# A transformer layer with retention and modulation: W1's and W2's loads in another order, b2's row later, the second gate's rows at step 13

### What is the reference?

```python
mod = (_silu(L0_c) @ L0_wmod).reshape(8, 6, 1, -1)
sa, ca, ga, sb, cb, gb = (mod[:, i] for i in range(6))
ga = (2 * (ga >= 0) - 1) * jnp.maximum(jnp.abs(ga), 0.25)   # gb likewise
h = _layernorm(x) * (1 + ca) + sa
x = x + ga * attn(h)      # retention: q, k, v per head (8 x 128), decay, group norm, silu(h @ W_G) * Y @ W_O
h = _layernorm(x) * (1 + cb) + sb
hidden = h @ W1 + b1                                        # 1024 -> 4096
q = hidden + quantum_phase * (w_imag * sin(theta + hidden * 0.1)) * 0.1
x = x + gb * (relu(q) @ W2 + b2)                            # 4096 -> 1024
```

### Which lines change?

Steps are those of the first block's W1. GpSimd's queue issues four blocks of W1's first quarter before the last four rows of gb's columns and the other four between them, instead of all behind them. W1's fourth quarter is issued without a wait for a step between its blocks. W2's quarters are issued in the order 1, 0, 2, 3 (counted from 0) instead of 0, 1, 2, 3: quarter 1 from step 2 and quarter 0 from step 10 with a step between blocks, quarters 2 and 3 without. b2's row stands behind quarter 2 instead of quarter 0. The matmuls and the copy of the second gate move from step 9 to step 13, and VectorE's clamp of its column from step 4 to step 9.

```diff
--- before.py
+++ after.py
@@ -127,7 +127,7 @@
             order += [("q", 8 * t + s), ("k", 8 * t + s), ("wo", t - 1, s)]
     narrow = len(order)
     for fk in range(32):
-        if fk == 9:
+        if fk == 13:
             order += [("gb_row", 0), ("gb_row", 1)]
         order.append(("w1", 0, fk))
         if 10 <= fk < 18:
@@ -646,35 +646,35 @@
                 for k in range(2, 4):
                     summed("cb", k + 2)
                     row_load("gb", k)
+                wait_full(gpsimd, ("vg", 3, 7))
+                for dk in range(4):
+                    w1_block(0, dk)
                 for k in range(4, 8):
                     summed("gb", k - 4)
                     row_load("gb", k)
-                for dk in range(8):
-                    wait_full(gpsimd, ("vg", 3, 7 + dk))
-                    w1_block(0, dk)
+                    w1_block(0, k)
                 for h in range(8):
                     wait_full(gpsimd, ("q", 24 + h))
                     for f in (2 * h % 8, 2 * h % 8 + 1):
                         w1_block(1 + h // 4, f)
+                wait_full(gpsimd, ("k", 31))
                 for h in range(8):
-                    wait_full(gpsimd, ("w1", 0, h) if h > 0 else ("k", 31))
                     w1_block(3, h)
                 gpsimd.wait_ge(s_gated, 32)
+                for f in range(8):
+                    wait_full(gpsimd, ("w1", 0, f + 2))
+                    w2_block(1, f)
                 gpsimd.wait_ge(s_cons, ITEM[("x2", 7)] + 1)
                 for f in range(8):
-                    wait_full(gpsimd, ("w1", 0, f + 8))
+                    wait_full(gpsimd, ("w1", 0, f + 10))
                     w2_block(0, f)
+                wait_full(gpsimd, ("wo", 3, 7))
+                for f in range(8):
+                    w2_block(2, f)
                 for n in (28, 29):
                     gpsimd.wait_ge(s_st[xr_of[n]], 16 * (xr_nth[n] + 1))
                 wait_copied(gpsimd, ("wo", 3, 6))
                 gpsimd.dma_start(gbb2[:, :], b2_h.to_broadcast([128, D])).then_inc(s_b2, 16)
-                for f in range(8):
-                    wait_full(gpsimd, ("w1", 0, f + 16))
-                    w2_block(1, f)
-                wait_full(gpsimd, ("wo", 3, 7))
-                for f in range(8):
-                    wait_full(gpsimd, ("w1", 0, f + 24))
-                    w2_block(2, f)
                 for f in range(8):
                     w2_block(3, f)
 
@@ -1241,7 +1241,7 @@
                         key, n = ("w1", t, fk), 32 * t + fk
                         if t == 0:
                             last_tail(fk)
-                        if t == 0 and fk == 9:
+                        if t == 0 and fk == 13:
                             gate_copy(1, gb)
                         wait_full(scalar, key)
                         if n >= 2:
@@ -1621,7 +1621,7 @@
                                              ALU.add, ALU.max).then_inc(s_act, 1)
                         if t == 0 and 10 <= fk < 18:
                             residual(3, fk - 10)
-                        if t == 0 and fk == 4:
+                        if t == 0 and fk == 9:
                             clamp_column("gb", gb_c, diag[1])
                         if t == 0 and 5 <= fk < 9:
                             ln2_normalise(1, fk - 5)
```

### Where does the old version spend its time?

One profiled execution on the slowest core, in us unless ns is written; L12 is line 12 of the kernel. 1 busy time (PEld: TensorE's weight loads), 2 busy tenths in 40 slices (PEclk: granted clock), 3 DMA queues, 4 the chain that ended last, 5 costly groups with the idle time before them and its releaser, 6 DMA issues.

```text
span 831.0 us, 13533 instructions; the slowest of 8 cores (824.1 to 831.0 us)
## 1 busy us (share of the span) xinstructions
PE 784.3 (94%) x4092; PEld 373.3 (45%) x4092; DVE 505.5 (61%) x1028; ACT 325.3 (39%) x764; POOL 104.3 (13%) x158
## 2 busy tenths in 40 slices
PE   3469999999999999999999899999999999999998
PEld 2224455555455545553444344444444444444443
DVE  5777568777758757869591157762257822477422
ACT  2956266756536635673140204331023320144000
POOL 0118375100000042121042000000000000000000
PEclk9979999999999999999999999999999999999999
DMA  8997997675556589999999742132220232200121
GB/s 260 331 315 204 271 204 210 185 211 151 128 164 186 144 218 223 199 218 163 210 157 188 122 151 68 35 81 77 76 88 1 72 97 74 64 1 1 41 80 57
DMA packets 79767, 119.02 MB, mean 143 GB/s; under 512 B 39377, under 2 KB 39633, under 8 KB 79698
## 3 DMA queue, kind: packets, MB, share of 16 engines
q1 hardware_dynamic: 61696, 75.51, 32.4%
q0 software_dynamic: 17424, 42.48, 25.2%
q10 hardware_dynamic: 578, 0.18, 0.1%
HBM read 113.95 MB, written 16.78 MB: 157 GB/s over the span
## 4 chain that ended last, share of the span: by engine, by line
PE 77%; DMA 11%; DVE 5%; issue 3%; ACT 1%; POOL 1%; DVEq 0%; SPq 0%; ACTq 0%; POOLq 0%
PE pb L970 25%; PE pb L898 23%; PE pb L773 12%; PE pb L762 7%; PE pb L873 5%; DMA w2q<-L_ffn_W 3%; DMA wvf<-L_attn_Wv 2%; DMA xres<-L_attn_X 2%; DMA row<-wmod_T 2%; DVE vmean L1405 1%; DMA slot<-wmod_T 1%; DMA cols_sb<-cols 1%; PE pb L853 1%; PE pb L837 1%; PE pb L857 1%
## 5 line engine op out<-in xcount | busy, mean ns | idle before, releaser
L898 PE MATMUL pb<-w2q,act 128*128 128x512 bf16 x1024 | 223.4, 381 | 2.7 <-DMA w2q<-L_ffn_W 2.7
L970 PE MATMUL pb<-hT,w1q 128*128 128x512 bf16 x1024 | 224.1, 379 | 1.6 <-DVE xres L1485 1.5
L1249 ACT ACTIVATE u<-pb,be_c 128x512 bf16<-128x512 f32 x128 | 87.8, 688 | 227.7 <-PE pb L970 210.4
L898 PEld LDWEIGHTS pb<-w2q,act 128*128 128x128 bf16 x1024 | 100.5, 98 | 124.9 <-issue 5.3
L970 PEld LDWEIGHTS pb<-hT,w1q 128*128 128x128 bf16 x1024 | 99.7, 98 | 122.2 <-issue 3.5
L1616 DVE SCALAR_TENSOR_TENSOR t<-u,ap_c,pb 128x512 f32<-128x512 bf16 x128 | 95.4, 745 | 36.2 <-ACT u L1249 34.8
L1644 DVE TENSOR_TENSOR t<-pb,gb 128x512 f32<-128x512 f32 x32 | 22.1, 692 | 151.4 <-PE pb L898 151.2
L1620 DVE TENSOR_SCALAR act<-t,vecs_sb 128x512 bf16<-128x512 f32 x128 | 62.4, 488 | 14.1 <-DVE t L1616 0.5
L773 PE MATMUL pb<-hT,wq 128*128 128x512 bf16 x256 | 60.5, 379 | 1.0 <-DVE qring L1426 1.0
L773 PE MATMUL pb<-hT,wk 128*128 128x512 bf16 x256 | 60.5, 379 | 0.0
L873 PE MATMUL pb<-wo,gT 128*128 128x512 bf16 x256 | 59.8, 379 | 0.2 <-DVE t L1616 0.2
(11 more groups left out here) (149 smaller groups left out, 824.1 us busy)
## 6 DMA issues: line engine op xcount, KB each, us to landing
row<-wmod_T POOLq DMA_DIRECT2D x32, 512.0 KB, 7.2
slot<-wmod_T SPq DMA_DIRECT2D x16, 512.0 KB, 15.8
xres<-L_attn_X SPq DMA_DIRECT2D x32, 256.0 KB, 6.2
x_scratch<-xres SPq DMA_DIRECT2D x32, 256.0 KB, 4.0
slot<-x_scratch SPq DMA_DIRECT2D x16, 512.0 KB, 5.3
w1q<-L_ffn_W POOLq DMA_DIRECT2D x32, 256.0 KB, 24.6
w2q<-L_ffn_W POOLq DMA_DIRECT2D x32, 256.0 KB, 17.3
xres<-x_scratch SPq DMA_DIRECT2D x32, 256.0 KB, 3.7
```

The lines of the kernel that those rows point to most:

```text
L898: mm = tensor.matmul(p[:, :], act[:, fk, c * 128:(c + 1) * 128], w2[fk // 8][:, fk % 8, half * 512:(half + 1) * 512], start=(first and fk ...
L970: mm = tensor.matmul(p[:, :], w1[q][:, dk, f * 128:(f + 1) * 128], hT0[:, dk, :], start=(dk == 0), stop=(dk == 7))
L1249: scalar.activation(u_b[n % 2][:, :], bank(key)[:, :], AF.Sin, bias=be_c[:, fk:fk + 1], scale=0.1).then_inc(s_sin, 1)
```

### How long did it take before?

| what | value |
|---|---|
| time, median of 3 runs | 840.79 us (837.32 to 888.58) |
| the profiled execution | 832.55 us |
| its span, slowest core | 831.0 us (cores 824.1 to 831.0) |
| TensorE busy | 784.3 us (94%) |
| VectorE busy | 505.5 us (61%) |
| ScalarE busy | 325.3 us (39%) |
| GpSimd busy | 104.3 us (13%) |
| HBM read and written | 113.95 MB, 16.78 MB |
| mean granted TensorE clock | 0.989 to 0.997 of full speed |

### What did the forecast say?

The prediction took TensorE (94% busy) to bound the kernel; -4 us given back, +1.5 at b2's row and +1 at the residual's loads net -1.5 us, so 839 us from 840.8, range 833 to 846.

### What happened to the run time?

The edit cost 1.5% of the run time.

The changed kernel took 848.27 us (median of 4 runs, 846.31 to 854.11) against 839.43 us of the kernel before beside it: ratio 1.0148, 95% interval 1.0109 to 1.0187. It is slower by 1.5%. Ratios here compare fast runs alone: in some runs, whatever the kernel, the cores of one die or of both show a lower granted clock and the time is longer (888.58 us, one of the four before, is taken for one by its time), so the two medians, 8.8 us apart, do not give the ratio. The profiled execution has a span of 847.2 us on its slowest core (core 0); all cores lie between 833.6 and 847.2 us, where the kernel before had 824.1 to 831.0.

The account below looks back on a forecast made before the run.

Parts of the forecast that it names:

- 4 us given back: Around the down projection: smaller waits for W2 and the second gate plus filled DMA gaps together return 4 us.
- 1.5 us lost at b2's row: Fifth bank of the down projection: TensorE waits because b2 lands late, 0 to 3 us, taken as 1.5.
- 1 us at the residual's loads: Residual loads around 410 us meet a full queue; five banks hide most, TensorE loses 1 us more.
- W1's earlier start: W1's first blocks issued earlier fill a little more transfer time, beyond some 2.4 us filled in 400 to 416 us.
- b2's row would land near 442 us: Before the down projection's fifth group: b2 lands near 412 + 14 x 2.0 + 2 = 442 us; TensorE wants the bank at 442.6.
- 30 us for what stands ahead in the queue: GpSimd's queue at 412 us: about 14 W2 blocks ahead of b2, 2.0 us each, plus 2 us.
- W2's wait: TensorE's 2.7 us wait for W2, placed before its third quarter, should vanish.
- the gate's: TensorE's 1.4 us at the second gate's rows: most goes with the gate at step 13; its matmuls stay.
- way to the other side: b2 near 450 us, residual loads slower by half: TensorE stalls 7 and 3 us against 4 back, 6 us later, 846 us.

### Why was the prediction wrong?

The forecast was no real difference, 839 us, made of 4 us given back, 1.5 us lost at b2's row and 1 us at the residual's loads. The kernel came out 1.5% slower, which is 12 us. In the changed kernel TensorE did not wait for b2's row at all, and behind the residual's additions only 0.7 to 0.9 us (0.6 to 1.9 before): the loss came from a place that the sum had at nothing.

**The main cause: W1's blocks in flight beside the DMA transposes.** The forecast booked W1's earlier start as a gain, a filled gap in the transfers. That was the step that failed. At the same moment the SyncE queue issues the four transposes that make the input of the first feed-forward block. On core 0 they were issued from 299.21 us before, W1's first block at 306.96, and a transpose landed in 6.6 us (median of the four). With four blocks issued at 295.74, 3 us ahead, it took 25.2 us; over the cores the medians went from 3.5 to 9.5 us to 18.9 to 25.2 us. ScalarE came to its modulation of that input and stood 11 to 21 us, the copy of ktm (an input of the key-value product) behind it in program order was late, and TensorE stood 9.1 to 19.5 us, once, on every core. The granted clock was 0.50 in that idle stretch, the 1.2 GHz level: eight matmuls right behind it took 3.62 us instead of 1.89. With this move alone in the kernel before, the ratio was 1.0190. With the same blocks held back until the transposes had landed, these took 4.2 us and the wait was gone. With only four blocks ahead and the other four behind the gate rows the ratio was 1.0171 and the wait 11.1 to 17.5 us. So the overlap with W1's blocks is the cause of the slow transposes and of this wait, and that is shown; by what mechanism a load holds a transpose that long is not.

The Trainium skill, "DMA: Bandwidth & Descriptors", section "Queues, rings and completion order", says that each DMA engine takes turns between the queues by the packet, and its section "Issuing engines are not separate DMA queues" that transfers of all issuing engines interleave on the same 16 engines. The trace agrees in kind, in that transposes of SyncE's queue went from 6.6 to 25.2 us on core 0 beside GpSimd's loads. The plain loads suffered far less in the same stretch: the gb rows on GpSimd's queue landed in 8.3 to 10.2 us over the cores, after 7.0 to 8.7 before.

The trace of the kernel before held the warning (core 6, SyncE's queue and a wait of ScalarE):

```profile
435.96 30.99 SPq L449 DMA_TRANSPOSE hT<-hpre  x4
...
ACT hT L1019 <- DMA hT<-hpre: 31.2, 1, 31.2
```

These are the next block's transposes, beside W2's loads. Their issue took 31 us and ScalarE waited 31.2 us; it cost nothing only since TensorE had some 55 us of down projection to do meanwhile. At 300 us it has less: in the changed kernel, core 0, TensorE had work until 330.6 us, and the last transpose landed at 348.26.

**The second cause: b2's row behind one quarter more.** The forecast said that b2's row would land near 442 us, that VectorE would empty no bank before it, and that TensorE would stand at the fifth group of the down projection for 0 to 3 us. The engine, the place and the chain were right; in the changed kernel the wait reached nobody, but with only W1's part put back it was 3.3 to 11.3 us. The landing was mis-sized: on the slowest core b2 was issued at 426.35 and VectorE had it at 454.87. The forecast's 30 us for what stands ahead in the queue was about right (28.3 measured); its start, 412 us, was not. It left out that b2's issue also waits for two stores of the residual: the wait stood in the trace before, 14.1 us long with the issue at 417.20, and under the fuller queue those stores ran later still, so that b2 was issued at 420.3 to 427.3 us over the cores instead of 409.7 to 417.5. With W1 and b2 both put back the ratio was 0.9997, with W1 alone put back 1.0128. The difference, 1.3%, is what b2's place costs when it is the first thing in the way, with one reservation: the edit that puts b2 ahead also starts the quarter behind it 8 to 20 us later. TensorE's waits behind the residual were 1.3 to 5.3 us with it and 2.3 to 5.6 us without, so of its waits only the one behind b2 went.

**The two do not add.** Both changed 1.0148, b2 late alone 1.0128, W1 early alone with b2 in its old place 1.0159. Where the transposes hold TensorE 9 to 20 us at 330 us, W2 and b2's row catch up meanwhile. b2's issue came 17 to 19 us ahead of the down projection instead of 13 to 15, its landing took 17.5 to 22.2 us instead of 23.2 to 29.2, VectorE's wait for it fell from 12 to 18 us to 5 to 7.5, and TensorE did not stand at the down projection at all. This is why putting back either part alone shows nearly nothing, and why it was wrong to think, before the first part was put back, that the transposes are the whole loss.

**The gains were read rightly but over-counted, and were paid back.** The forecast had 4 us given back. W2's wait of 1.3 to 2.7 us vanished, but only three of the cores had it, and the gate's went from 1.4 to 0.8 us: 0.6 or 0.7 us on five cores and 1.9 to 3.3 us on three. (TensorE's wait for W2 was for its last quarter, behind 136 of the 256 matmuls, and not before its third, as the forecast has it.) With both harmful parts put back these gains are there, but TensorE's waits behind the residual's additions are 1.3 to 5.3 us instead of 0.6 to 1.9, as VectorE waits 10 to 18 us for the residual's loads instead of 1 to 10. The forecast had 1 us for this; core by core it measured 0.6 to 3.8 there, and at most 0.3 in the changed kernel. The net of what is left is nothing (0.9997, 0.9976 to 1.0018).

The forecast's way to the other side, b2 near 450 us with slow residual loads, had a loss of nearly the right size by another path; its 6 us on top of 840.8 are 846.8 and not 846, already outside the stated range. The first block's transposes stand in neither.

Not tried: an earlier start of W1 between the transposes' landing and the gate rows with b2 early; b2's row early with the quarter behind it left at its early start.

### What carries over to other kernels?

Before loads are pulled into a gap of the transfers, look at what other queues issue in it, and at who waits for that. Here four bulk loads issued 3 us ahead of short DMA transposes cost TensorE 9.1 to 19.5 us, and the trace before had the same pair elsewhere, hidden, with its price. A small transfer that an in-order engine needs goes ahead of bulk loads on a shared queue, and its landing is reckoned from its issue, with all that the issue itself waits for. When undoing one suspect gives nothing back, undo them together before acquitting it: two waits in a row hide each other.

### What did the runs show of the hardware?

With plain loads of another queue issued ahead of them, DMA transposes landed 2.4 to 5.4 times later than in the kernel before, core by core (core 0: 6.6 to 25.2 us, core 6: 3.5 to 18.9), where 512 KB row loads of that same stretch took at most 1.4 times as long (7.0 to 8.7 us before, 8.3 to 10.2 now). The SyncE queue was held too: on core 0 its four transposes took 34.65 us to issue instead of 8.29, so the stores and loads of the residual behind them were issued from 333.53 us instead of 315.19.
